# Residual addition ahead of the value eviction (attention), and one transpose for two rows' lowest sums (third layer)

### What does this kernel compute?

```python
# first layer: attention along the rows, 4 heads of 32
x = _layernorm(pair, gamma, beta)
q, k, v = ...                               # x @ Wq, x @ Wk, x @ Wv
bias = x @ Wb
gate = jax.nn.sigmoid(x @ Wg + bg)
attn = softmax(einsum('bijhd,bikhd->bijkh', q, k) + bias[:, None], axis=-2)
out = gate * einsum('bijkh,bikhd->bijhd', attn, v)
return out @ Wo + bo                        # added to the layer's input

# third layer: per row a 128x128 graph A (top 9 of the correlations, normalised),
# then 8 Runge-Kutta steps of a linear equation in y
rhs(y) = alpha * (I - A) @ y + (A @ y) @ theta_w.T
return jax.nn.relu(y_end)                   # added to the layer's input
```

### Which lines change?

In the attention VectorE's residual addition (L752 before) moves ahead of the eviction of the values (L745 before), with its wait. In the third layer ScalarE writes the last `z` of a half with the lowest part of both rows side by side; one transpose turns both into the next 128 columns of bank 3, in place of two matmuls with the identity per half; VectorE gets one more addition per half, and the counts of its semaphore double.

```diff
                 if own:
                     shift_head(g, b, 3)
+                if older:
+                    dve.wait_ge(out_made, g - 1)
+                    inner = m.pairs(HALF * (g - 2), HALF)
+                    dve.scalar_tensor_tensor(out=inner, in0=total_bank[:, 0:PAIR]..., scalar=m.bo[:, :], in1=inner, op0=ALU.add, op1=ALU.add).then_inc(x1_ready, 1)
+                if own:
                     dve.wait_ge(th_ready, g + 1)
                     ...
                     last.then_inc(v_ready, 1)
-                if older:
-                    dve.wait_ge(out_made, g - 1)
-                    ...  # the same addition

 # keep_z, ScalarE
+                if k == 3:
+                    kept = kept.rearrange("p n x -> p (n x)").rearrange("p (g n d) -> p n g d", g=2, n=HALF)
+                    act.activation(kept, m.quad[:, HALF * half:HALF * (half + 1), 0:2 * C].rearrange("p n (g d) -> p n g d", g=2),
+                                   ACT.Copy).then_inc(z_ready[half], 1)

 # finish, VectorE
                 dve.scalar_tensor_tensor(out=held[half], in0=yT[g % 4][:, col(half)], scalar=m.c0[:, :], in1=B[3][:, 0:L], ...)
-                dve.wait_ge(held_ready[half], g + 1)
+                dve.wait_ge(held_ready[half], 2 * g + 1)
+                dve.tensor_tensor(held[half], held[half], B[3][:, L:2 * L], ALU.add).then_inc(held_ready[half], 1)
+                dve.wait_ge(held_ready[half], 2 * g + 2)

 # final, TensorE
+                pe.transpose(B[3][:, L:2 * L], zs[half][1][:, 0, :], ident)
                 for e in range(HALF):
-                    pe.matmul(B[3][e * C:(e + 1) * C, 0:L], zs[half][1][:, e, C:2 * C], a4[g % 2][:, col(HALF * half + e)],
-                              start=True, stop=False, skip_group_check=True)
-                for e in range(HALF):
-                    last = pe.matmul(B[3][e * C:(e + 1) * C, 0:L], zs[half][1][:, e, 0:C], ident, start=False, stop=True,
-                                     skip_group_check=True)
+                    last = pe.matmul(B[3][e * C:(e + 1) * C, 0:L], zs[half][1][:, 1, e * C:(e + 1) * C], a4[g % 2][:, col(HALF * half + e)],
+                                     start=True, stop=True, skip_group_check=True)

 # TensorE, ahead of the correlations of the next group (L1524 before)
-                        pe.wait_ge(held_ready[0], r + 1)
+                        pe.wait_ge(held_ready[0], 2 * r + 2)
```

More of the change, by code:

```diff
@@ L740, in _ @@
                     shift_head(g, b, 3)
+                if older:
+                    dve.wait_ge(out_made, g - 1)
+                    inner = m.pairs(HALF * (g - 2), HALF)
+                    dve.scalar_tensor_tensor(out=inner, in0=total_bank[:, 0:PAIR].rearrange("p (i c) -> p i c", i=2),
+                                             scalar=m.bo[:, :], in1=inner, op0=ALU.add, op1=ALU.add).then_inc(x1_ready, 1)
+                if own:
                     dve.wait_ge(th_ready, g + 1)
@@ L748, in _ @@
                     last.then_inc(v_ready, 1)
-                if older:
-                    dve.wait_ge(out_made, g - 1)
-                    inner = m.pairs(HALF * (g - 2), HALF)
-                    dve.scalar_tensor_tensor(out=inner, in0=total_bank[:, 0:PAIR].rearrange("p (i c) -> p i c", i=2),
-                                             scalar=m.bo[:, :], in1=inner, op0=ALU.add, op1=ALU.add).then_inc(x1_ready, 1)
                 if past:
@@ L1282, in keep_z @@
                 place = 2 * (3 - k)
-                act.activation(zs[half][k % 2], m.quad[:, HALF * half:HALF * (half + 1), place * C:(place + 2) * C],
-                               ACT.Copy).then_inc(z_ready[half], 1)
+                kept = zs[half][k % 2]
+                if k == 3:
+                    kept = kept.rearrange("p n x -> p (n x)").rearrange("p (g n d) -> p n g d", g=2, n=HALF)
+                    act.activation(kept, m.quad[:, HALF * half:HALF * (half + 1), 0:2 * C].rearrange("p n (g d) -> p n g d", g=2),
+                                   ACT.Copy).then_inc(z_ready[half], 1)
+                else:
+                    act.activation(kept, m.quad[:, HALF * half:HALF * (half + 1), place * C:(place + 2) * C],
+                                   ACT.Copy).then_inc(z_ready[half], 1)
             for s in range(-1, GROUPS + 2):
@@ L1289, in _ @@
                     if a >= 4:
-                        act.wait_ge(held_ready[1], a - 3)
+                        act.wait_ge(held_ready[1], 2 * (a - 3))
                     act.activation(yT[a % 4], x_of(a), ACT.Identity, scale=m.scale2[:, :], bias=m.shift2[:, :]).then_inc(y_ready, 1)
@@ L1503, in _ @@
                     horner(r, 1, 0)
-                    pe.wait_ge(held_ready[1], r)
+                    pe.wait_ge(held_ready[1], 2 * r)
                     final(r, 0)
@@ L1580, in _ @@
                     if r is not None:
-                        pe.wait_ge(held_ready[1], r + 1)
+                        pe.wait_ge(held_ready[1], 2 * r + 2)
                     for n in range(ROWS):
```

### What did one profiled run look like?

One profiled execution on the slowest core, in us unless ns is written; L12 is line 12 of the kernel. 1 busy time (PEld: TensorE's weight loads), 2 busy tenths in 40 slices (PEclk: granted clock), 3 DMA queues, 4 the chain that ended last, 5 costly groups with the idle time before them and its releaser, 6 DMA issues. The chain is left out here.

```text
span 1288.9 us, 25804 instructions
## 1 busy us (share of the span) xinstructions
PE 1104.4 (86%) x9639; PEld 771.7 (60%) x9639; DVE 715.9 (56%) x3496; ACT 569.2 (44%) x1161; POOL 324.7 (25%) x466
## 2 busy tenths in 40 slices
PE   3666288888888886998599999999999999999778
PEld 2422076666666663344477677767776777777577
DVE  2511066666666665222566766676666766676235
ACT  1299466666555553001244444444444444444200
POOL 0100055555555552100012221222122211222211
PEclk9697589999999997998699999999999999999969
DMA  7000000000000000000000000000000000000002
GB/s 151 1 1 4 5 3 2 2 2 2 3 2 2 2 3 1 1 1 9 1 2 1 1 2 2 1 1 2 1 1 2 1 2 1 1 1 1 1 28 108
DMA packets 11488, 11.38 MB, mean 9 GB/s; under 512 B 4324, under 2 KB 9188, under 8 KB 11364
## 3 DMA queue, kind: packets, MB, share of 16 engines
q1 hardware_dynamic: 9266, 9.08, 2.6%
q10 hardware_dynamic: 2098, 0.65, 0.3%
HBM read 5.14 MB, written 4.23 MB: 7 GB/s over the span
## 5 line engine op out<-in xcount | busy, mean ns | idle before, releaser
L1451 PE MATMUL quad<-theta,nat 128*128 128x512 f32 x512 | 240.7, 593 | 0.0
L639 POOL TENSOR_TENSOR nat<-nat,arena 128x512 f32<-128x512 f32 x128 | 132.6, 1048 | 114.6 <-DVE arena L703 114.6
L1258 POOL TENSOR_TENSOR nat<-nat,const 128x512 f32<-128x512 f32 x32 | 40.6, 1268 | 444.0 <-DVE nat L1389 444.0
L1283 ACT ACTIVATE flat<-quad 128x256 f32<-128x256 f32 x256 | 94.9, 384 | 87.5 <-PE quad L1459 72.7
L1459 PEld LDWEIGHTS quad<-flat 128*128 128x128 f32 x768 | 104.6, 190 | 46.5 <-ACT flat L1283 25.1
L1459 PE MATMUL quad<-flat 128*128 128x128 f32 x768 | 123.8, 284 | 2.8 <-ACT flat L1283 1.7
L1451 PEld LDWEIGHTS quad<-theta,nat 128*128 128x128 f32 x512 | 87.5, 191 | 61.7 <-issue 61.7
L703 DVE CUSTOM_DVE_ANT_0 nat<-quad,arena 128x128 f32<-128x128 f32 x512 | 113.2, 282 | 9.8 <-PE quad L788 9.8
L662 ACT ACTIVATE nat<-bank 128x512 f32<-128x512 f32 x128 | 69.6, 595 | 101.7 <-PE bank L796 101.7
L1360 DVE SCALAR_TENSOR_TENSOR flat<-nat,c,duo 128x128 f32<-128x128 f32 x64 | 22.0, 344 | 106.5 <-PE duo L1470 106.5
L667 ACT ACTIVATE nat<-nat 128x512 f32<-128x512 f32 x128 | 77.2, 633 | 5.6 <-POOL nat L639 5.5
(11 more groups left out here) (382 smaller groups left out, 2285.1 us busy)
## 6 DMA issues: line engine op xcount, KB each, us to landing
out<-nat SPq DMA_DIRECT2D x16, 256.0 KB, 2.0
arena<-flat SPq DMA_DIRECT2D x64, 4.0 KB
const<-in_constants ACTq DMA_DIRECT2D x1, 400.5 KB, 3.2
arena<-in_L_conv_Ws SPq DMA_DIRECT2D x1, 240.0 KB
flat<-arena SPq DMA_DIRECT2D x3, 32.0 KB, 4.3
nat<-in_x SPq DMA_DIRECT2D x4, 0.2 KB, 11.9
arena<-in_L_conv_Wq ACTq DMA_DIRECT2D x1, 32.0 KB, 6.1
arena<-in_L_conv_Wk ACTq DMA_DIRECT2D x1, 32.0 KB, 6.7
```

The lines of the kernel that those rows point to most:

```text
L639: pool.tensor_tensor(scored, scored, of_head(least[b], h).broadcast_to([128, ROWS, L]), ALU.subtract).then_inc(lowered, 1)
L1258: pool.tensor_tensor(quarters(rem), quarters(rem), ident.unsqueeze(1).broadcast_to([128, ROWS, 128]), ALU.add).then_inc(diag_added, 1)
L1283: act.activation(zs[half][k % 2], m.quad[:, HALF * half:HALF * (half + 1), place * C:(place + 2) * C], ACT.Copy).then_inc(z_ready[half], 1)
L1451: return pe.matmul(m.quad[:, n, :], vT[:, col(n)], m.theta[:, part, :], start=(part == 0), stop=False, skip_group_check=True)
```

### What were the times without the change?

| | |
|---|---|
| median of 3 runs | 1290.49 us (1289.76 to 1291.64) |
| profiled execution | 1290.73 us, span 1288.9 us |
| PE (TensorE matmul) busy | 1104.4 us, 86% |
| PEld (weight loads) busy | 771.7 us, 60% |
| DVE (VectorE) busy | 715.9 us, 56% |
| ACT (ScalarE) busy | 569.2 us, 44% |
| POOL (GpSimd) busy | 324.7 us, 25% |

### What did the forecast say?

The prediction took the attention step to be a ring through several engines, and TensorE to have hardly a gap in the third layer. It summed 1290.5 - 38.7 (attention) - 5 (third layer) = 1246.8, predicting 1247 us, range 1239 to 1257.

### Faster or slower?

Change in run time: -3.7%.

| | before | after |
|---|---|---|
| median | 1290.12 us (4 runs) | 1242.24 us (4 runs, 1242.11 to 1242.64) |
| ratio after / before | | 0.9627, 95% interval 0.9614 to 0.9639 |
| span of the profiled execution | 1288.9 us | 1240.4 us |

What follows compares the result with a forecast made beforehand.

Steps and rivals of the forecast that it cites:

- the main cause: Attention: TensorE stands still for VectorE's residual addition, which is late only because it stands behind the eviction waiting for ScalarE's tanh.
- that term: Attention: all of TensorE's idle time ahead of the new sums, 38.7 us over 30 waits, was to be gained.
- the moved addition would fit: Attention: the residual addition, 0.47 us, would run in VectorE's 1.37 us idle time, ending before the weighting does.
- nothing else would then hold the step back: Attention: new sums would follow the weighting at once, scores moving with them; VectorE's statistics would end about when earlier scores do.
- the net gain: Third layer: 8 us saved on TensorE less 3 us charged for VectorE's added operation, 5 us net.
- the loads' count: Third layer, TensorE: one transpose replaces four loads and matmuls per half, saving 0.13 us, 8 us over 2 halves and 32 steps.
- the charge for VectorE: Third layer: VectorE's extra addition, about 0.35 us per half, delays the first half's release; charged 0.1 us a step, 3 us.

### Why the prediction came out as it did: the main cause was right, three sizes were off

Predicted were 1247 us (1239 to 1257), a gain of 43.5 us from the 1290.5 us then measured; measured were 1242.24 us, 47.9 us less than the kernel before.

**The main cause is TensorE's wait for the residual addition in the attention.** Before, this addition stood on VectorE behind the eviction of the values, which waits for ScalarE's tanh; the new sums of the next group write the bank that the addition reads, so TensorE stood still until it was done, and the scores, which start the next step, stood behind. The change moves the addition into VectorE's idle time ahead of the tanh. With this move alone the kernel took 1248.13 us against 1291.0, and the step fell from 10.50 to 8.97 us. With VectorE's new order kept and only TensorE made to wait for the eviction of the values as well, it took 1282.80 us and 10.20 us a step. So the gain is not that VectorE's chain is shorter: it is the time at which the sums may start. They started 0.90, 2.11 and 2.41 us after the weighting in the changed kernel, with the wait put back and in the kernel before, and the steps took 8.97, 10.20 and 10.50 us.

**The size of that term was too small.** The prediction summed TensorE's idle time ahead of the new sums, 38.7 us over 30 steps; the stage became 44.8 us shorter. The idle time of a matmul row counts from the modelled end of the matmul before it. The last weighting ends by the profile 1.08 us after its group's start, but the new sums, when nothing holds them, start 0.90 us after that start: the tail of one group overlaps the head of the next. When TensorE was made to wait for the eviction of the values, the matmul row fell short by as much: it showed 1.03 us of idle time, and the step was 1.23 us longer. In the kernel before, the wait on the weight-load row of the new sums showed 46.7 us, 1.59 us a step, against 1.33 on the matmul row (L802 is the weighting, L810 the new sums, L788 the scores):

```profile
PEld duo L810 <- DVE img L752: 46.7, 30, 1.6
```

```profile
309.97 0.81 PEld L802 LDWEIGHTS duo<-nat,arena 128*32 128x32 f32 x32 [0.39 <-issue]
312.38 0.81 PEld L810 LDWEIGHTS duo<-nat,arena 128*32 128x32 f32 x32 [1.59 <-DVE img L752]
313.38 0.76 PEld L788 LDWEIGHTS quad<-arena 32*128 32x128 f32 x24 [0.20 <-issue]
```

The loads of the new sums now begin 0.80 us after those of the weighting, and began 2.41 us after them before; 0.09 us of the 1.61 go to a longer stretch from these loads to those of the scores (1.00 before, 1.09 after). That leaves 1.52 us, and 1.53 us a step were measured. The Trainium skill, Perfetto Trace Analysis, section "Tensor Engine Instruction (MATMUL, LD_WEIGHTS)", says that the profiler estimates a matmul's end from its size and does not observe it. This trace agrees: the next group started 0.90 us after the start of a group that is shown as 1.08 us long.

**That the moved addition would fit, and that nothing else would then hold the step back, was right.** It ran at 246.47 to 246.95, inside the weighting's 246.35 to 247.43. The subtraction that opens the next step still waits for the scores (9.7 us over 32 groups, 4.3 of them once, else under 0.2 each), so VectorE's tail is not the new limit, though it comes close: its last statistic ended 0.16 us before the first subtraction.

**In the third layer the net gain was about right, but by luck: two terms were off, and their misses cancel.** Predicted were 8 us saved on TensorE less 3 us for VectorE's extra addition; with this part alone the kernel took 1285.22 against 1291.0 us, 5.8 us less. On TensorE a step saves 0.20 us, not the 0.26 of the loads' count. The count leaves out the gap ahead of the 64-column loads, which the change does not remove: in the first half it was 0.12 us by the rows before (907.11 to 907.23) and is 0.17 us behind the transpose now. No run tried what sets it. The loads around the last matmuls of the first half, in the kernel before and in the changed one:

```profile
906.58 0.53 PEld L1459 LDWEIGHTS quad<-flat 128*128 128x128 f32 x4
...
907.23 0.20 PEld L1467 LDWEIGHTS duo<-flat 128*64 128x64 f32 x4
...
907.61 0.91 PEld L1512 LDWEIGHTS bank<-nat 128*64 128x64 f32 x16
```

```profile
860.34 0.53 PEld L1468 LDWEIGHTS quad<-flat 128*128 128x128 f32 x4
...
860.79 0.14 PEld L1475 LDWEIGHTS duo<-const,flat 128*128 128x128 f32 x1
...
861.10 0.20 PEld L1477 LDWEIGHTS duo<-flat 128*64 128x64 f32 x4 [0.17 <-issue]
...
861.30 0.87 PEld L1519 LDWEIGHTS bank<-nat 128*64 128x64 f32 x16
```

From the first load of L1468 to the first of L1519 it is 0.96 us; the same stretch took 1.03 us before (906.58 to 907.61), a saving of 0.07 where 0.13 was expected. In the second half a wider stretch, from the loads of `theta` to the next group's, went from 2.51 to 2.40 us. And the charge for VectorE was not due: with its extra operation added alone to the kernel before, the time was 1290.39 against 1291.0 us, ratio 0.9997. The operation took 0.29 us, not 0.35, and ended 0.08 us before TensorE loaded the correlations that wait for it, which it did no later than before the change.

**Not foreseen** were 1.3 us that came back at the start of the third layer (below).

### What carries over to other kernels?

When an engine works in a fixed order, an operation that another engine waits for should not stand behind one that itself waits for a third: look for the idle time on the line ahead of it, and check when its own inputs are there. What a removed wait of TensorE is worth is better read from the idle time of the weight-load row, or from start to start of the two groups, than from the idle time between a modelled end and the next start: here 46.7 us and 38.7 us, against 44.8 us that came back. A step's landmark on a quiet engine (here one GpSimd copy per step) gives the gain of each stage to a tenth of a microsecond and shows what came back elsewhere.

### What did the runs show of the hardware that was not expected?

TensorE's granted clock rises at another time in the third layer's first step, though the same code runs there. The layer starts at the low level of 1.2 GHz. These two stretches begin, to within 0.3 us, at the first addition of the diagonal and last 9 and 8 us; columns: busy time of the engines, granted clock (1.00 is 2.4 GHz), DMA share, GB/s. Kernel before:

```profile
626.00:635.00 9.00, 4.77 (x18) 3.50 (x18) 4.47 (x27) 1.51 (x5) 1.02 (x1) 0.52 0.00 0
635.00:643.00 8.00, 7.57 (x60) 5.96 (x61) 5.02 (x30) 4.08 (x8) 0.34 (x1) 1.00 0.01 2
```

The changed kernel, and then the attention part alone:

```profile
581.00:590.00 9.00, 4.77 (x18) 3.50 (x18) 4.66 (x28) 1.32 (x5) 1.21 (x1) 0.50 0.00 0
590.00:598.00 8.00, 7.38 (x51) 5.88 (x52) 3.47 (x23) 3.12 (x6) 0.00 (x0) 0.76 0.01 2
```

```profile
580.00:589.00 9.00, 4.77 (x18) 3.51 (x18) 4.68 (x28) 1.28 (x4) 1.24 (x1) 0.50 0.00 0
589.00:597.00 8.00, 7.35 (x41) 6.27 (x42) 3.44 (x23) 3.26 (x6) 0.00 (x0) 0.57 0.01 2
```

In the first 9 us TensorE did the same work in all three (18 matmuls, 4.77 us). In the 8 us behind, the mean clock was 1.00, 0.76 and 0.57, and 60, 51 and 41 matmuls ran. The first two steps took 33.54, 34.84 and 36.41 us. With the third layer's part alone they took 33.44 us, with VectorE's extra operation alone 33.45 us, and with the attention part and TensorE's wait put back 33.43 us. So the two long ones are the two kernels with the short attention step of 8.97 us, whose third layer starts some 45 us earlier than before; whether the loss comes with that and is part of the change's price, or falls as it may, was not tried. Up to 2.9 us of a measured difference can lie there, half of what the third layer's part is worth.
